# Rounding of the inner layer norm placed one projection later on ScalarE, and the exponential table loaded behind the last gelu

### Which function is being tuned?

```python
def ffn_layer(x, g, bln, W1, b1, W2, b2):
    mu = x.mean(-1, keepdims=True)
    var = ((x - mu) ** 2).mean(-1, keepdims=True)
    xn = (x - mu) / jnp.sqrt(var + 1e-05) * g + bln
    hg = xn @ W1 + b1
    a, gate = jnp.split(hg, 2, -1)
    return a * jax.nn.gelu(gate, approximate=False) @ W2 + b2
for i in range(DEPTH):          # 6 layers, 16 heads of 64, windows of 64 tokens
    x = attn_layer(shift_tokens(x), Wqkv[i], q_scale[i], k_scale[i], Wo[i]) + x
    x = ffn_layer(shift_tokens(x), ln_g[i], ln_b[i], W1[i], b1[i], W2[i], b2[i]) + x
```

### What was edited?

ScalarE's rounding gets a step of its own, `xn_high`, in the place one projection behind the scaling; where no projections are left (the last pass) it follows both scalings. The steps of VectorE keep their places. The table set of the exponential is loaded right behind the last gelu of a pass and no longer at the first scores.

```diff
             if not qkv:
-                order = ["mean", "var", ("xn", 0), ("xn", 1), ("xn_low", 0), ("xn_low", 1), ("up", 0)]
+                order = ["mean", "var", ("xn", 0), ("xn", 1), ("xn_high", 0), ("xn_high", 1), ("xn_low", 0), ("xn_low", 1), ("up", 0)]
...
-            between = {(0, 2): ["mean"], (0, 4): ["var"], (0, 5): [("xn", 0)], (1, 0): [("xn", 1)], (1, 1): [("xn_low", 0)], (1, 2): [("xn_low", 1)], (1, 4): [("up", 0)],
+            between = {(0, 2): ["mean"], (0, 4): ["var"], (0, 5): [("xn", 0)], (1, 0): [("xn_high", 0), ("xn", 1)], (1, 1): [("xn_high", 1), ("xn_low", 0)],
+                       (1, 2): [("xn_low", 1)], (1, 4): [("up", 0)],
...
-                    elif name == "xn":
+                    elif name == "xn_high":
                         k = at[0]
                         act.wait_ge(scaled.sem, scaled.at(it, k + 1))
                         act.activation(xn[:, k, :].bitcast(F32R), ln.xc[:, k, :], ACT.Identity, bias=gb[:, 1, k:k + 1])\
...
                         act.activation(gate[0:rows, :], ps[0:rows, 0, :], ACT.Gelu, bias=b1[0:rows, 1, f:f + 1])\
                             .then_inc(gate_ready.sem, 1)
-                        gelu_last = True
+                        gelu_last = f < NF - 1
+                        if not gelu_last:
+                            act.preload_act_table_set("natural_log_exp_and_others")
                     elif name == "scores":
                         if gelu_last:
                             act.preload_act_table_set("natural_log_exp_and_others")
```

### What does the profiler show before the change?

One profiled execution on the slowest core, in us unless ns is written; L12 is line 12 of the kernel. 1 busy time (PEld: TensorE's weight loads), 2 busy tenths in 40 slices (PEclk: granted clock), 3 DMA queues, 4 the chain that ended last, 5 costly groups with the idle time before them and its releaser, 6 DMA issues. The chain is left out here.

```text
span 4270.9 us, 69854 instructions
## 1 busy us (share of the span) xinstructions
PE 3926.1 (92%) x27388; PEld 2099.6 (49%) x27388; DVE 2666.7 (62%) x4492; ACT 2083.6 (49%) x5405; POOL 1267.8 (30%) x1054
## 2 busy tenths in 40 slices
PE   8988889897999999999999999999999999997988
PEld 3543444353555555554555555555555555553543
DVE  2334458526776776777776776777776776674432
ACT  2222222225556656665556656665556556661232
POOL 0012000004422652355522652355432552330000
PEclk9999999898999999999999999999999999998899
DMA  2000000003000210011000210011000210010000
GB/s 64 1 23 1 13 20 1 20 1 98 23 16 16 61 33 14 19 51 43 25 16 19 58 33 14 18 53 42 24 17 17 58 33 14 19 38 13 0 23 20
DMA packets 70825, 114.53 MB, mean 27 GB/s; under 512 B 21676, under 2 KB 41320, under 8 KB 70248
## 3 DMA queue, kind: packets, MB, share of 16 engines
q1 hardware_dynamic: 70504, 110.11, 9.3%
HBM read 61.85 MB, written 4.19 MB: 15 GB/s over the span
## 5 line engine op out<-in xcount | busy, mean ns | idle before, releaser
L1879 POOL TENSOR_TENSOR l2f_by_token<-l2f_by_token,l2f_sin_part 128x512 f32<-128x512 f32 x384 | 509.7, 1328 | 1702.9 <-DVE l2f_sin_part L1701 1702.9
L41 PE MATMUL l2f_ps<-l2f_wqkv,l2f_xs 128*128 128x512 f32 x1152 | 688.3, 597 | 88.6 <-DVE l2f_sin_part L1701 83.1
L1957 ACT ACTIVATE l2f_by_token<-l2f_ps,l2f_neg_max 128x128 f32<-128x128 f32 x1536 | 548.9, 419 | 33.6 <-DVE l2f_neg_max L1709 33.4
L42 PE MATMUL l2f_ps<-l2f_wqkv_low,l2f_xs 128*128 128x512 bf16 x1152 | 459.6, 399 | 0.0
L43 PE MATMUL l2f_ps<-l2f_wqkv,l2f_xs_low 128*128 128x512 bf16 x1152 | 457.7, 397 | 0.0
L1885 POOL TENSOR_TENSOR l2f_by_token<-l2f_by_token,l2f_rnorm 128x512 f32<-128x512 f32 x384 | 388.4, 1043 | 193.5 <-ACT l2f_rnorm L1935 193.5
L1697 DVE TENSOR_TENSOR l2f_by_token<-l2f_ps,l2f_rotary 128x512 f32<-128x512 f32 x384 | 263.4, 686 | 256.1 <-ACT l2f_qk_squares L1924 252.1
L1924 ACT ACTIVATE l2f_qk_squares<-l2f_ps 128x512 f32<-128x512 f32 x384 | 224.4, 591 | 376.5 <-PE l2f_ps L43 376.5
L1957 ACT ACTIVATION_READ_ACCUMULATOR l2f_by_token<-l2f_ps,l2f_neg_max 128x1 f32 x1536 | 382.0, 258 | 0.0
L1559 PE MATMUL l2f_ps<-l2f_qT,l2f_wo 128*128 128x512 f32 x768 | 378.4, 615 | 0.0
L42 PE MATMUL l2f_ps<-l2f_lows,l2f_w 128*128 128x512 bf16 (+2 forms) x864 | 341.6, 395 | 0.0
(11 more groups left out here) (439 smaller groups left out, 7351.8 us busy)
## 6 DMA issues: line engine op xcount, KB each, us to landing
l2f_v_by_window<-l2f_v_by_window SPq DMA_DIRECT2D x168, 256.0 KB, 3.1
l2f_by_token<-in_L_ffn_Wqkv SPq DMA_DIRECT2D x72, 256.0 KB, 2.9
l2f_by_token<-in_L_ffn_W SPq DMA_DIRECT2D x36, 256.0 KB, 2.9
l2f_wo<-in_L_ffn_Wo SPq DMA_DIRECT2D x6, 1024.0 KB, 5.6
l2f_rotary<-in_rotary SPq DMA_DIRECT2D x6, 512.0 KB, 3.7
x<-in_xT SPq DMA_DIRECT2D x2, 1024.0 KB, 6.5
l0f_w<-in_L_ffn_W SPq DMA_DIRECT2D x2, 1024.0 KB, 5.9
l1f_weights<-in_L_ffn_w SPq DMA_DIRECT2D x2, 1024.0 KB, 6.1
```

Source lines behind the costliest of these rows:

```text
L41: pe.matmul(out, weights[0].bitcast(F32R), moving[0].bitcast(F32R), start=start, stop=False)
L42: pe.matmul(out, upper(weights[0]), moving[1], start=False, stop=False)
L1879: pool.tensor_tensor(part, part, tsn[:, n % 2, :], ALU.add).then_inc(rope_ready.sem, 1)
L1957: ins = act.activation(prob[:, p % 2, (a2 * NT + t) * P:(a2 * NT + t + 1) * P], ps[:, h % 4, t * P:(t + 1) * P], ACT.Exp, bias=negmax[:, h ...
```

### How fast was the old version?

| | |
|---|---|
| median of 3 runs | 4269.78 us (4269.35 to 4282.9) |
| the profiled execution | 4272.7 us, span 4270.9 us |
| granted TensorE clock, mean | 0.968 |
| PE busy | 3926.1 us, 92% |
| VectorE (DVE) busy | 2666.7 us, 62% |
| ScalarE (ACT) busy | 2083.6 us, 49% |
| GpSimd (POOL) busy | 1267.8 us, 30% |

### What happened to the run time?

New time over old: 0.9879, so faster.

The kernel took 4223.98 us after the change (median; 4211.45 to 4227.88, 4 runs) against 4270.89 us before: a ratio of 0.9879, 95% interval 0.9852 to 0.9907, or by that ratio about 52 us less (the two medians lie 46.9 us apart). The profiled execution took 4227.88 us, its span is 4226.1 us.

What follows compares the result with a forecast made beforehand. TensorE was taken to set the time in 23 of 24 passes, gapless except projections waiting for PSUM banks VectorE had not read (83.1 us). 1.5 us a pass over 23 passes gave 34 us less: 4236 us, range 4222 to 4260.

Steps and rivals of the forecast that it cites:

- the rotations, the banks and the projections come earlier: In 23 of 24 passes, both squares run while VectorE scales, so rotations, PSUM banks and following projections come earlier.
- 1.27 to 1.99 us a pass, taken as 1.5: Gain per interleaved pass from the later roundings; over 23 passes 29 to 46 us, taken as 34 us.
- the upper bound: 1.99 us a pass: the 1.27 us plus the first rounding's 0.72 us, if VectorE's second scaling isn't held.
- The lower bound: 1.27 us a pass, VectorE's idle time, if its second scaling stays held by GpSimd and still ends at 2076.78.
- nothing is lost at the low parts: At the first up-projection, the low parts it needs move with the rotation, so the gain isn't lost there.
- the table load saves nothing: The 1.28 us load was hidden before 0.82 us of ScalarE idling for the maxima; moving it saves nothing.
- the sum: 1.5 us a pass over 23 passes, 34 us less: 4236 us, range 4222 to 4260.

### Why was the prediction right in kind and too small?

**The main cause.** ScalarE's rounding of the normed x stood ahead of the square that VectorE needed for its next rotation, and waited itself for VectorE. With the two roundings one projection later, and nothing else changed, the kernel took 0.9875 of its time (0.9854 to 0.9896), as with the whole change (0.9879). A period is the time from one pass's first residual sum of the attention output to the next one's. The 23 periods of the feed-forward stage fell by 58.2 us in the trace: about 42 us by the shorter waits themselves (23 at 1.82 us) and about 16 us by TensorE's clock, which no longer falls behind a pause (19 at 0.82 us). That the pause makes the clock fall is shown by nine idle matmuls put into it in the old order: the clock stayed at 1.00 there, the usual pass fell from 119.49 to 118.65 us, a pass whose clock had not fallen before stayed at 118.67, and the kernel took 0.9959 of its time (0.9941 to 0.9977). All 23 periods fell by 19.9 us there; what lies above the 16 is in passes whose length differs at the same clock too, and is not shown to be the clock's.

**That the rotations, the banks and the projections come earlier** was right. The second rounding waited 3.49 us for VectorE's scaling, and VectorE 1.27 us for the square behind it; now VectorE goes from the scaling to the rotation without idle time. Counted from the variance's exponential on ScalarE (1709.05 before, 1699.42 after), the second rotation starts 2.34 us earlier (1717.89 before, 1705.92 after).

**1.27 to 1.99 us a pass, taken as 1.5**, came out in its range, in part by luck. In a pass whose clock did not fall, the period went from 118.67 to 116.85 us, 1.82 us less. But the rotation came 2.34 us earlier, more than the upper bound, and the loss at the low parts, put at nothing, took some 0.6 back. The lower bound came from a doubt, that VectorE's second scaling stays held until GpSimd is done. It did not come true: the scaling ended at 1706.00, 0.9 us before GpSimd's four operations, which themselves took 4.50 us in place of 4.05. The Trainium skill, "SBUF — State Buffer", section "Who interferes with whom", says that a VectorE instruction with two SBUF inputs contends with a GpSimd instruction that reads SBUF, and that the order of issue decides who blocks. The durations agree: the scaling takes 1.42 to 1.62 us beside GpSimd and 0.74 alone. No run took GpSimd's work away to test it.

**That nothing is lost at the low parts** was wrong in size. The forecast had them move with the rotation. The two operations took 2.65 us in place of 2.06, with GpSimd busy beside them for longer; that this is the cause was not tested. At full clock the wait of the up-projection for them went from 0.49 to 1.07 us a pass. The totals, 6.4 us before and 29.4 after, make the loss look larger than it is: with the pause filled in the old order, and the clock at 1.00 throughout, this wait was 15.7 us. In the slowed passes of before, TensorE came to the up-projection too late to wait for the low parts, which hid a part of what the slow clock cost.

**That the table load saves nothing** was right. With the load moved alone the kernel took 0.9994 of its time (0.9981 to 1.0007).

**The step that failed** is the sum. It forecast 34 us less, at most 48 (4236 us, 4222 to 4260); the ratio makes it about 52. One pass was read and multiplied by 23, a shorter pause was priced by the microseconds that it lost, and TensorE's clock behind the pause had no term. In a usual pass of the kernel before, TensorE paused for 0.74 and 2.60 us and started again at 1719.23; from 1720.26 to 1723.70 it was granted 0.51, that is the lower of the clock's two levels, 1.2 GHz, and matmuls of 0.39 us took up to 0.65. Such a fall came in 19 of 23 passes. The pass that was read was one of the four where the clock stayed at 2.4 GHz (118.67 us; the usual one took 119.49). Twenty-three passes at 1.82 us in place of 1.5 give 42 us in place of 34, which the range would have held; 19 falls of the clock at 0.82 us give another 16: together the 58 that the passes gained. The clock of each stretch stood in the trace before, and comparing two passes would have shown it, though over a whole pass it hardly shows: 0.99.

The Trainium skill, "TensorE: Matmul & The Clock Gate", section "A second HAM failure mode: psum-queue depth-cycling", describes short idle times between groups of matmuls that cycle through PSUM banks, and a clock that goes back and forth with them. This kernel's ring of three banks resembles that case, with two pauses a pass, and the trace agrees: 0.57 in the 4 us behind the second pause, 1.00 there once it is filled.

The total shows less than the 58.2 us of the passes because the stages ahead of and behind them, which the change hardly touches, took 13.4 us longer in the profiled execution of after, at a granted clock of 0.93 and 0.88 in place of 0.94 and 0.89. A gain of one stage is therefore better read from its periods than from two totals.

### What carries over to other kernels?

An engine that works in order should not wait for a partner ahead of the work that the same partner needs next: put the waiting step behind it, and the two run side by side (here 1.82 us a pass). When a change shortens a pause of TensorE, look at the granted clock of the few microseconds behind the pause, and in several passes: here it was worth nearly half as much again as the shorter waits (0.82 us on 1.82). Where a pause can't be removed, idle matmuls in it can pay: here nine of them a pass made the kernel 0.4% faster (0.9959, 0.9941 to 0.9977).

### What did the runs show of the hardware that was not expected?

Behind two pauses as short as 0.74 and 2.60 us, with 2.1 us of matmuls and transposes between them, the clock fell to its lower level in 19 of 23 passes of one execution (for 3.4 us in the pass that was read), and not in the other four, with the same code and the same pauses (119.49 and 118.67 us). With 2.1 us of the second pause filled, or with the pauses at 1.04 and 1.07 us, all 23 periods were granted 1.00. In the run with the table load alone, three of the 23 periods were granted 0.97 and took 120.8 us: the same pauses can cost more than twice the 0.82 us.

Two operations side by side can both grow longer: GpSimd's scaling of the queries and keys rose to as much as 1.50 us (1.05 at most before) once VectorE's scaling fell in its middle and no longer near its end, and VectorE's took 1.42 us beside it where it takes 0.74 alone.
